# A MoE macaron layer: the first FFN gathers float32 weights, and its shared-expert work moves between the tiles' products

### What does this kernel compute?

```python
x = x + 0.5 * ffn(layernorm(x))
x = x + attn(layernorm(x))          # landmark attention, 64 landmarks
x = x + 0.5 * ffn(layernorm(x))     # the same weights again

def ffn(x):                          # per core 2048 tokens, D = 1024
    probs = softmax(x @ router_w + router_b)        # E = 64 experts
    tw, ti = top_k(probs, 8); tw = tw / sum(tw)
    routed = sum over e of weight(e) * (silu(x @ w1[e] + b1[e]) @ w2[e] + b2[e])    # H = 256
    shared = sum over 2 of silu(x @ sw1 + sb1) @ sw2 + sb2                          # HS = 2048
    return routed + shared
```

### Which lines change?

The first FFN gathers its expert weights from the float32 input, with the cast in the gather; the bf16 copy is read by the second FFN alone, and only that waits for the casts. Of the 32 casts 2 are issued at the start, 10 behind the first FFN's shared loads 4 to 7, and 20 in attention in four groups of five. The float32 w1 and w2 become one input, a row of 4096 each. In the first FFN 128 units move from ahead of the tile loop into it, over the first 177 tiles, and in both FFNs the units of a tile stand between its two products. The loads of the weights for K and V are planned at tile 180 instead of 95.

```diff
@@ -37,7 +37,7 @@
 NSW = 4
 NCG = 10
 
-CASTS_AFTER = {5: 2, 7: 6, 9: 2, 11: 6, 13: 2, 15: 5}
+CASTS_AFTER = {4: 3, 5: 3, 6: 2, 7: 2}
 
 
 C_I192, C_I64, C_KV, C_TOKV, C_IOP, C_AP4, C_F32 = 0, 192, 256, 272, 288, 289, 293
@@ -85,8 +85,11 @@
             gb = u[1] * 16 + b + NSW
             if gb < 16 * (u[1] + 1):
                 plan.append(("SW", gb))
-                for _ in range(CASTS_AFTER.get(gb, 0)):
-                    plan.append(casts.pop(0))
+                cast(CASTS_AFTER.get(gb, 0))
+
+    def cast(n):
+        plan.extend(casts[:n])
+        del casts[:n]
 
     def route(f):
         return ([("CNT", f), ("END", f), ("VPOS", f), ("WSEL", f)]
@@ -112,33 +115,28 @@
             for u in rest[:per]:
                 unit(u)
             rest = rest[per:]
-        if f == 0:
-            for u in rest:
-                unit(u)
-            rest = []
-        assert not casts
+        if f == 1:
+            assert not casts
         plan.extend(("UG", f, j) for j in range(3))
         plan.extend(("WG", f, j) for j in range(NST))
         for j in range(2):
             plan.append(("T", f, j))
             plan.append(("UG", f, j + 3))
         n, done = len(rest), 0
+        steps = NTL - 14 if f == 0 else NTL
         for s in range(NTL):
             plan.append(("M1", f, s))
             if s + 2 < NTL:
                 plan.append(("T", f, s + 2))
                 if s + 5 < NTL:
                     plan.append(("UG", f, s + 5))
-            while done < n * (2 * s + 1) // (2 * NTL):
+            while done < min(n, n * (s + 1) // steps):
                 unit(rest[done])
                 done += 1
             plan.append(("M2", f, s))
             if s + NST < NTL:
                 plan.append(("WG", f, s + NST))
-            while done < n * (2 * s + 2) // (2 * NTL):
-                unit(rest[done])
-                done += 1
-            if f == 0 and s == NTL // 2:
+            if f == 0 and s == NTL - 11:
                 plan.append(("WK",))
                 plan.append(("WV",))
         plan.extend(("CG", f, n) for n in range(NCG))
@@ -152,12 +150,14 @@
                 plan.extend(("LNA", 1, t) for t in range(4 * g, 4 * g + 4))
 
     def attention():
+        cast(5)
         for t in range(NT + 1):
             if t < NT:
                 plan.append(("K", t))
             if t >= 1:
                 plan.append(("KL", t - 1))
         plan.append(("WQ",))
+        cast(5)
         plan.append(("KLE",))
         for t in range(NT + 2):
             if t < NT:
@@ -185,12 +186,12 @@
                     plan.append(("LOG", 1, g))
                     plan.append(("TOP", 1, g))
         plan.extend(("SW", gb) for gb in range(18, 20))
+        cast(5)
 
     plan.append(("LOAD",))
     plan.extend(("SW", gb) for gb in range(NSW))
     plan.append(("XIN",))
-    plan.extend(casts[:9])
-    del casts[:9]
+    cast(2)
     ffn(0)
     attention()
     ffn(1)
@@ -209,8 +210,7 @@
     bqkv_in = din("bqkv", (3, D))
     wr_in = din("wr", (128, NDK * E))
     rb_in = din("rb", (1, E))
-    w1_in = din("w1", (E * 128, NDK * H))
-    w2_in = din("w2", (E * 128, 2 * D))
+    w_in = din("w", (E * 128, NDK * H + 2 * D))
     b1_in = din("b1", (E, H))
     b2x_in = din("b2x", (E + ES, D))
     sw_in = din("sw", (16, 128, 4096))
@@ -413,9 +413,8 @@
                     for g in range(4):
                         e.wait_ge(d_x[g], 16)
                 elif k == "CAST":
-                    r, h = (it[1] // 2) * 512, it[1] % 2
-                    e.dma_start(out=wbf[r:r + 512, h * 2048:h * 2048 + 2048],
-                                in_=(w2_in if h else w1_in)[r:r + 512, :]).then_inc(d_cast, 16)
+                    r = it[1] * 256
+                    e.dma_start(out=wbf[r:r + 256, :], in_=w_in[r:r + 256, :]).then_inc(d_cast, 16)
                 elif k == "UG":
                     f, j = it[1:]
                     n = f * NTL + j
@@ -436,10 +435,11 @@
                     if j == 0:
                         e.wait_ge(dve_w, f + 1)
                         e.wait_ge(pe_inv, NT * (f + 1))
-                        e.wait_ge(d_cast, 16 * 32)
+                        if f == 1:
+                            e.wait_ge(d_cast, 16 * 32)
                     if j >= NST:
                         e.wait_ge(pe_m2, 2 * (n - NST + 1))
-                    e.indirect_dma_start(out=ws[j % NST], out_offset=None, in_=wbf,
+                    e.indirect_dma_start(out=ws[j % NST], out_offset=None, in_=wbf if f == 1 else w_in,
                                          in_offset=bass.IndirectOffsetOnAxis(ap=widx[:, j:j + 1].bitcast(U32), axis=0),
                                          bounds_check=top_w, oob_is_err=False).then_inc(d_w[j % NST], 16)
                 elif k == "CG":
@@ -1068,8 +1068,8 @@
         wq=rows(L0_attn_Wq), wk=rows(L0_attn_Wk), wv=rows(L0_attn_Wv),
         bqkv=np.stack([f32(L0_attn_bq), f32(L0_attn_bk), f32(L0_attn_bv)]),
         wr=rows(L0_ffn_router_w), rb=f32(L0_ffn_router_b).reshape(1, E),
-        w1=f32(f32(L0_ffn_w1).reshape(E, NDK, 128, H).transpose(0, 2, 1, 3).reshape(E * 128, NDK * H)),
-        w2=f32(f32(L0_ffn_w2).reshape(E, 2, 128, D).transpose(0, 2, 1, 3).reshape(E * 128, 2 * D)),
+        w=f32(np.concatenate([f32(L0_ffn_w1).reshape(E, NDK, 128, H).transpose(0, 2, 1, 3).reshape(E * 128, NDK * H),
+                              f32(L0_ffn_w2).reshape(E, 2, 128, D).transpose(0, 2, 1, 3).reshape(E * 128, 2 * D)], axis=1)),
         b1=f32(L0_ffn_b1),
         b2x=np.concatenate([f32(L0_ffn_b2), f32(L0_ffn_sb2)], axis=0),
         sw=f32(np.stack([s1, s2], axis=1).reshape(16, 128, 4096)),
```

### Where does the old version spend its time?

The page is one execution under the profiler, slowest core; times in us unless marked ns, Lnnn a source line. Parts: engine busy times, 40 slices in busy tenths (PEclk is TensorE's granted clock), DMA queues, the critical chain, the costliest instruction groups (busy, mean ns, idle before and its releaser), DMA issues.

```text
span 3754.1 us, 52031 instructions; the slowest of 8 cores (3679.1 to 3754.1 us)
## 1 busy us (share of the span) xinstructions
PE 2342.0 (62%) x17734; PEld 1352.1 (36%) x17734; DVE 1385.0 (37%) x1952; ACT 978.4 (26%) x1685; POOL 1129.3 (30%) x1095
## 2 busy tenths in 40 slices
PE   1667669396666466661017975766888798799300
PEld 0333324144444344440012433323554455556100
DVE  2323521013222233335872244542333233233567
ACT  0221211013333333330011233222333343344100
POOL 1000000004444344446640000002444344344566
PEclk9878989699888888885558986888999999999655
DMA  9989969997788856668960111006778777666799
GB/s 185 114 97 121 98 94 113 123 126 253 258 278 264 252 191 212 206 224 268 283 204 1 23 34 54 4 0 162 260 245 245 231 236 208 196 224 217 252 314 316
DMA packets 209607, 674.57 MB, mean 180 GB/s; under 512 B 64939, under 2 KB 65515, under 8 KB 188240
## 3 DMA queue, kind: packets, MB, share of 16 engines
q0 software_dynamic: 144672, 445.13, 52.5%
q1 hardware_dynamic: 64688, 226.11, 16.2%
HBM read 858.40 MB, written 284.16 MB: 304 GB/s over the span
## 4 chain that ended last, share of the span: by engine, by line
PE 47%; DMA 26%; issue 11%; DVE 7%; ACT 5%; POOL 2%; another core or an unknown queue 1%; ACTq 0%; DVEq 0%; SPq 0%; POOLq 0%
PE p L478 43%; DMA arena<-wbf,widx 15%; DMA arena<-y_dram,sidx 5%; PE p L492 4%; DMA arena<-sw 3%; ACT arena L742 2%; DVE st L810 1%; DVE x_sb L974 1%; DMA u_dram<-arena 1%; POOL arena L453 1%; DMA sb_sb<-sb 1%; POOL arena L430 1%; DVE arena L941 1%; ACT uT L706 1%
## 5 line engine op out<-in xcount | busy, mean ns | idle before, releaser
L478 PE MATMUL p<-arena 128*128 128x128 bf16 (+5 forms) x10392 | 1382.9, 290 | 652.0 <-ACT arena L742 226.9
L478 PEld LDWEIGHTS p<-arena 128*128 128x128 bf16 (+2 forms) x10392 | 791.9, 103 | 1230.0 <-issue 853.1
L965 DVE COPY arena<-p 128x512 f32<-128x512 f32 x764 | 494.5, 685 | 1058.9 <-PE p L478 933.1
L492 PE MATMUL p<-cbf_sb,arena 128*128 128x128 bf16 x3440 | 303.7, 239 | 459.6 <-DVE arena L834 392.8
L430 POOL DMA_INDIRECT arena<-u_dram,tidx x382 | 382.4, 1001 | 679.1 <-PE p L492 617.6
L442 POOL DMA_INDIRECT arena<-wbf,widx x382 | 378.7, 991 | 489.9 <-PE p L478 187.8
L478 PE MATMUL p<-uT,arena 128*128 128x512 bf16 x2048 | 483.1, 390 | 21.4 <-DMA arena<-sw 18.3
L742 ACT ACTIVATE arena<-p,b1sel 128x128 bf16<-128x128 f32 x764 | 239.0, 364 | 926.4 <-PE p L478 875.7
L956 DVE SCALAR_TENSOR_TENSOR x_sb<-p,x_sb 128x512 f32<-128x512 f32 x256 | 176.3, 691 | 700.3 <-PE p L478 695.0
L492 PEld LDWEIGHTS p<-cbf_sb,arena 128*128 128x128 bf16 x3440 | 244.0, 108 | 475.3 <-issue 475.0
L734 ACT COPY arena<-p 128x1024 bf16<-128x1024 bf16 x382 | 386.7, 1012 | 81.1 <-PE p L492 72.5
(11 more groups left out here) (103 smaller groups left out, 699.2 us busy)
## 6 DMA issues: line engine op xcount, KB each, us to landing
y_dram<-arena SPq DMA_DIRECT2D x382, 512.0 KB
wbf<-w POOLq DMA_DIRECT2D x32, 2048.0 KB, 94.4
arena<-sw POOLq DMA_DIRECT2D x32, 1024.0 KB, 15.4
x_sb<-x SPq DMA_DIRECT2D x4, 2048.0 KB, 46.3
u_dram<-arena SPq DMA_DIRECT2D x32, 256.0 KB, 2.1
out<-x_sb SPq DMA_DIRECT2D x16, 512.0 KB, 8.3
arena<-u_dram,tidx POOLq DMA_INDIRECT x382
arena<-wbf,widx POOLq DMA_INDIRECT x382
```

The costliest lines, as they stand in the source:

```text
L478: return e.matmul(out=out, lhsT=lhsT, rhs=rhs, start=start, stop=stop, skip_group_check=True)
L492: ins = e.transpose(out=dst[:, dk * 128:dk * 128 + 128], in_=src[:, dk * n:dk * n + n], identity=idn)
L965: e.tensor_copy(out=yt[n % 3][:, dc * 512:dc * 512 + 512], in_=p01[:, dc * 512:dc * 512 + 512]).then_inc(dve_y, 1)
```

### What were the times without the change?

| | us |
|---|---|
| median of three runs | 3854.99 (3770.82 to 3899.11) |
| profiled execution | 3755.67 |
| its span, slowest core | 3754.1 |
| TensorE busy in the span | 2342.0 (62%) |
| VectorE busy | 1385.0 (37%) |
| GpSimd busy | 1129.3 (30%) |
| first weight gather issued | 834.9 |

### What did the forecast say?

The software DMA queue, filled by casts until the first weight gather, was taken to bound the first FFN. Terms of -195, +62 and -27 us gave -160 of 3755; repeated runs being higher, about 3640 us, likely range 3490 to 3790.

### Faster or slower?

Slower: a run takes 2.6% more time than it did.

The change made the kernel slower: 3883.45 us median against 3826.81 us, ratio 1.0259 with a 95% interval of 1.0169 to 1.0349: slower beyond the noise, though the interval does not settle whether by 2%. A few runs of either kernel fell into disturbed stretches of several per cent, which the medians include and the ratio leaves out.

What follows compares the result with a forecast made beforehand.

Steps and rivals of the forecast that it cites:

- The start of the tile loop: Before the first FFN's loop: ten casts among shared loads delay routing to near 640 us; the loop starts some 195 us earlier.
- The DMA price of a float32 gather: First FFN loop: float32 gathers add about 1 us of DMA time per tile, from about 3.4 to 4.5 us.
- nearly saturated. I take 4.8 us, 917 us for 191 tiles against 855: First FFN loop: DMA needs 4.5 us a tile, TensorE 4.2; taken as 4.8, so the loop grows by 62 us.
- The units in the loop: First FFN loop: 128 units between products, two for three tiles, give 4.2 us a tile by TensorE; 4.5 without units.
- The other casts hide in attention: Attention: the remaining casts cost no time, since DMA is only 0.10 busy there.
- The second FFN: Second FFN: loses half of its 54.1 us wait on the activation, counted as -27 us.
- The way that I named for a slower kernel: First FFN: 64 float32 gathers, each open ten microseconds more, add 640 us, not 62; kernel near 3930 us; chance slower 0.11.
- -195 + 62 - 27 = -160: Whole kernel: earlier loop start -195 us, longer first loop +62, second FFN's activation wait -27; together -160 us of 3755.

### Why was the prediction wrong?

The forecast was 3640 us, faster; the kernel takes 3883.45 us, a ratio of 1.0259 to before. The main cause is the float32 gather of the first FFN, which moves twice the bytes and is waited for: the first tile loop took 1162.2 us against 875.6 before, and with half the bytes gathered and all else as changed it took 917.6 us, and the kernel 3667.67 us in its one run. About 245 us of the loop hang on those bytes; the earlier start of the loop gave back 180.

**The start of the tile loop: right.** I had said that ten casts put among the shared loads would hold routing until about 460 us and that the loop would start near 640 us instead of 835. TensorE's third wait for a shared load ended at 459 us (417.07 + 42.05), and the first gather came at 655.0. What I treated as a given was a second loss of its own: with the ten casts all queued behind the last of those four loads the first gather came at 516.6 us and the kernel took 3769.26 us, 0.9978 of the kernel before, which took 3779.26 us in the runs of that series. So the order of the casts cost 138 us of the loop's start, and without it the change is level.

**The DMA price of a float32 gather: right.** I had worked out about 1 us more DMA time for each tile. In the DMA records of the two first loops the packets that land 8 KB have a median of 309 ns before and 635 ns after, and their sum over 16 engines is 219 us before and 459 us after, four shared loads among the latter: 240 us more, 1.26 a tile, or about 1.1 without those loads. In the run with half the bytes, where a packet of a weight gather reads 8 KB of float32 and lands 4 KB, the median is 324 ns. So a cast costs by the bytes of its larger side, here the float32 that it reads: 16 KB in 635 ns is 25.8 GB/s an engine, 8 KB in 309 ns is 26.5. The Trainium skill ("DMA: Bandwidth & Descriptors", Specifications) gives about 27 GiB/s for one engine, which is 29.0 GB/s; both rates here lie about a tenth below it.

**The step that failed** was "nearly saturated. I take 4.8 us, 917 us for 191 tiles against 855": I set the mean DMA time of a tile beside its TensorE time and took little more than the larger, as if the gathers hid behind the other tiles' work. They did not hide before the change either: in the first tile loop of the kernel before, TensorE had waited 127.6 us for weight gathers, and the forecast gave that wait no term. So the time added to a gather came on top. The loop needed 6.1 us a tile (1162.2 / 191), with DMA 0.75 busy on the mean, where 4.5 of 4.8 us would have been 0.94.

A slot's next weights are gathered when its tile is done and are wanted three tiles later. Even for a gather that stood alone in the queue this was too short: two of them were open for about 12 us where two before had been open for about 9, and TensorE waited some 6 us for each where it had waited 2 to 3. Where several gathers stood in the queue together the waits were longer: TensorE waited 20 us at a DMA share of 0.98, and in the 10 us after it the share was 0.28. Over all waits of more than 2 us the DMA engines were full, and 0.65 busy in the rest of the loop. With bf16 gathers and the units in the loop TensorE waited 142.4 us for weights; with float32 gathers, 331.4.

A second part came with the waits: the clock. The same 6404 matmuls kept TensorE busy 767.73 us at a granted clock of 0.83 in the changed loop, and 705.56 us at 0.92 with bf16 gathers. In the 20 us wait the granted clock was 0.58 of full speed, in the 7 us of work before it 1.00 and in the 10 us of work behind it 0.82; its two levels are 1.2 and 2.4 GHz, so 0.58 is mostly the lower one. Waits (331.4 - 142.4 = 189) and slower matmuls (62) make up 251 of the 256 us by which the changed loop is longer than the one with bf16 gathers (905.9 us). The run with half the bytes agrees: 198 us of waits and about as much for the matmuls (705.90 us at 0.92, with 95 of the 6404 missing from the trace), against 245.

**The units in the loop: right in kind.** Between the products they took the wait on the activation from 172.7 to 35.9 us. With them ahead of the loop and float32 gathers the kernel took 4041.84 us, and the loop was still 1049 us long. With them inside and bf16 gathers it was 906 us, 30 us more than before for 128 units more. They hide well with bf16 gathers; they were not the cause.

**"The other casts hide in attention": wrong by 35 us.** The stretch from the gathers per token to the second routing took 897.7 us against 863.0. The chain that ended last in it has two stores of normalised tokens, 23.57 and 23.71 us each, both at a DMA share of 1.01, nearly all of it the 32 KB packets of casts. VectorE waited there for a store buffer, and TensorE for VectorE: that wait rose from 263.7 to 302.4 us. In the run with all casts ahead of the first tile loop, and so none in attention, the stretch took 864.8 us.

**The second FFN: half right.** I had expected 27 us from the activation wait. In its loop that wait fell from 54.1 us to nothing shown, but the wait on weight gathers rose from 66.6 to 120.5 us, and the stage gained 15 us only. My reading, which no run tests, is that the tile that no longer waits for its activation arrives sooner at weights that land no sooner.

The way that I named for a slower kernel, gathers standing open longer, was the right one with the wrong size and condition: the condition was float32 gathers no faster than the casts in DRAM, but an engine moved their bytes at 25.8 GB/s against 26.5 for bf16, and each of the 64 gathers was exposed for about 3 us more (204 / 64), not ten. That its figure of 3930 us lies near the measured time is luck: it takes 640 us of gathers and some 250 us that units would hide, a term for which I had no row.

Summed as forecast, -195 + 62 - 27 = -160; as measured, -180 + 287 + 35 - 15 = +127. The loop alone turns the sign.

### What carries over to other kernels?

A DMA share well under one does not mean that larger transfers hide, least of all when an engine already waits for them: look at the stretches in which an engine waits, and if the DMA engines are full there, added bytes go straight to the wait. Issuing such loads further ahead may help; no run here tried it. Moving a cast into a gather saves the round trip through DRAM but makes every gather as large as its float32 source, on the path that TensorE waits for. And where bulk copies share a queue with loads that the next work needs, put them behind those loads, not between them: here the tile loop then began 138 us earlier, and the kernel took 3769.26 us in place of 3883.45.

### What did the runs show that I had not expected?

- The page's HBM read rose from 858.40 to 1058.68 MB, although the software queue's bytes stayed at 445.13 MB. The difference, 200.28 MB, is exactly 191 x 128 x 8192 bytes: that figure counts all 191 gathers of the loop, those too whose rows are out of bounds and move nothing. The packets that land 8 KB in the loop, 9026, are enough for 70 loads of 128 rows, and four of these are shared loads. So that line overstates the traffic of gathers that skip.
- The wait for an activation, once hidden, came back as a wait for weights in the second FFN (54.1 us gone, 53.9 us more), although its gathers still read the bf16 copy.
